# Cross-attention on 8 cores: softmax maxima laid into their rows by DMA instead of turned on TensorE, and the row scores issued one unit ahead

**Profiler page.** The page is one execution under the profiler, slowest core; times in us unless marked ns, Lnnn a source line. Parts: engine busy times, 40 slices in busy tenths (PEclk is TensorE's granted clock), DMA queues, the critical chain, the costliest instruction groups (busy, mean ns, idle before and its releaser), DMA issues.

```text
span 497.0 us, 10537 instructions; the slowest of 8 cores (493.9 to 497.0 us)
## 1 busy us (share of the span) xinstructions
PE 470.0 (95%) x4468; PEld 418.2 (84%) x4468; DVE 368.4 (74%) x405; ACT 204.0 (41%) x396; POOL 77.7 (16%) x54
## 2 busy tenths in 40 slices
PE   0899999999899999999999999999999999999992
PEld 0798989989698998989898998989898998988770
DVE  2535879787777978788777968788777968788675
ACT  3435433365334333455434333445434334443331
POOL 4303000034300000033400000033400000100312
PEclk9999999999899999999999999999999999999996
DMA  7878441748228270747428270746428470717201
GB/s 230 216 199 215 95 94 26 167 107 174 55 62 214 61 163 3 162 99 172 95 55 190 93 164 2 163 101 155 110 58 192 129 165 2 161 27 155 54 1 37
DMA packets 20478, 57.44 MB, mean 116 GB/s; under 512 B 9352, under 2 KB 9480, under 8 KB 20176
## 3 DMA queue, kind: packets, MB, share of 16 engines
q1 hardware_dynamic: 20432, 56.78, 48.8%
HBM read 18.28 MB, written 0.46 MB: 38 GB/s over the span
## 4 chain that ended last, share of the span: by engine, by line
PE 87%; DVE 6%; DMA 5%; ACT 1%; issue 1%; SPq 0%; ACTq 0%; DVEq 0%
PE ps_keys L407 15%; PE ps_rows L387 9%; PE ps_o L424 7%; PE ps_v L367 6%; PE ps_k L343 6%; PE ps_v L368 6%; PE ps_v L369 6%; PE ps_k L345 5%; PE ps_k L344 5%; DMA raw_sb<-ctxT 3%; PE ps_k L367 3%; PE ps_v L343 3%; PE ps_k L368 3%; PE ps_k L369 3%; PE ps_v L345 3%; PE ps_v L344 3%
## 5 line engine op out<-in xcount | busy, mean ns | idle before, releaser
L831 DVE TENSOR_REDUCE m_raw_sb<-ps_rows 112x1 f32<-112x1500 f32 x64 | 110.1, 1720 | 84.7 <-PE ps_rows L387 84.7
L843 DVE TENSOR_REDUCE p_sum_sb<-p_ring_sb 125x112 f32<-125x1344 f32 x61 | 156.1, 2558 | 0.0
L684 ACT ACTIVATE p_ring_sb<-ps_keys 125x448 f32<-125x448 f32 x192 | 97.6, 544 | 77.3 <-PE ps_keys L407 77.2
L407 PEld LDWEIGHTS ps_keys<-qt_sb,kk_sb 99*125 99x125 f32 x768 | 98.8, 188 | 10.2 <-ACT p_ring_sb L684 3.8
L407 PE MATMUL ps_keys<-qt_sb,kk_sb 99*125 99x112 f32 x768 | 100.9, 267 | 1.6 <-ACT p_ring_sb L684 1.6
L367 PE MATMUL ps_v<-wv_hi_sb,c_hi_sb 128*125 128x256 f32 x248 | 73.4, 296 | 0.0
L368 PE MATMUL ps_v<-wv_lo_sb,c_hi_sb 128*125 128x256 f32 x248 | 69.9, 282 | 0.0
L369 PE MATMUL ps_v<-wv_hi_sb,c_lo_sb 128*125 128x256 f32 x248 | 69.7, 281 | 0.0
L343 PE MATMUL ps_k<-c_hi_sb,wk_hi_sb 128*128 128x500 f32 x124 | 51.3, 413 | 12.7 <-ACT c_hi_sb L646 12.6
L999 POOL TENSOR_TENSOR qt_sb<-q_sb,const_sb 96x448 fp32r<-96x448 f32 x16 | 14.9, 931 | 294.9 <-PE ps_keys L407 276.0
L674 ACT CAST qt_sb<-ps_rows 3x112 fp32r<-3x112 f32 x64 | 15.3, 240 | 99.7 <-PE ps_rows L393 99.6
(11 more groups left out here) (89 smaller groups left out, 639.6 us busy)
## 6 DMA issues: line engine op xcount, KB each, us to landing
kk_sb<-k_hi_sb SPq DMA_DIRECT2D x128, 187.5 KB, 3.4
raw_sb<-ctxT SPq DMA_DIRECT2D x24, 500.0 KB, 5.9
kk_sb<-k_lo_sb SPq DMA_DIRECT2D x64, 187.5 KB, 3.3
p_ring_sb<-wvT SPq DMA_DIRECT2D x2, 512.0 KB, 11.4
p_ring_sb<-wqT SPq DMA_DIRECT2D x1, 1024.0 KB, 10.3
wo_out_sb<-woT SPq DMA_DIRECT2D x1, 1024.0 KB, 8.0
q_sb<-q_nat_sb SPq DMA_DIRECT2D x36, 28.0 KB, 1.9
p_ring_sb<-wkT SPq DMA_DIRECT2D x1, 768.0 KB, 12.5
```

The lines of the kernel that those rows point to most:

```text
L407: mm = nc.tensor.matmul(ps_keys[n % 2][0:SC, c * PW:(c + 1) * PW], kk[0:KR + 3, j, at:at + SC], q, start=True, stop=True)
L684: nc.scalar.activation(p_ring[0:SC, u % NPR, i * SH:(i + 1) * SH], ps_keys[n % 2][0:SC, 0:SH * PW].rearrange("p (c n) -> p c n", c=SH), AC ...
L831: nc.vector.tensor_reduce(m, ps_rows[0:PW, :, 0:SQ], AX.XY, ALU.max).then_inc(raw_max_ready, 1)
L843: nc.vector.tensor_reduce(p_sum[0:SC, t % 2, j], p_ring[0:SC, u % NPR].rearrange("p c n -> p n c"), AX.X, ALU.add).then_inc(sum_ready, 1)
```

**Timings so far.**

| what | value |
|---|---|
| median of 3 executions | 500.85 us (499.69 to 504.3) |
| the profiled execution's own time | 498.74 us |
| its span on the slowest core | 497.0 us (the cores: 493.9 to 497.0) |
| TensorE multiplies (PE) busy | 470.0 us, 95% |
| VectorE (DVE) busy | 368.4 us, 74% |
| ScalarE (ACT) busy | 204.0 us, 41% |
| share of TensorE in the chain that ended last | 87% |
| 64 turns of maxima on TensorE (L393) | 13.9 us busy, 218 ns each |
| TensorE waits for a maximum at a turn (L393) | 1.3 us in 2 waits |
| TensorE waits for exponentials (L407) | 1.6 us in 2 waits |
| row maxima on VectorE (L831) | 64 of 1,720 ns |
| chunk sums on VectorE (L843) | 61 of 2,558 ns |
| a DMA of keys into `kk`, issue to landing | 3.4 us |
| a DMA of query blocks (28 KB, `q_sb<-q_nat_sb`), issue to landing | 1.9 us |
| twelve issues of such query DMAs in a row, on the sync engine's queue | 8.30 us |

**Task.**

```python
Q = (hidden_states @ Wq.T + bq).reshape(B, L, NH, HD)
K = (vision_features @ Wk.T + bk).reshape(B, Vn, NH, HD)
Vv = (vision_features @ Wv.T + bv).reshape(B, Vn, NH, HD)
scores = jnp.einsum('blhd,bvhd->bhlv', Q, K) / np.sqrt(HD).astype(np.float32)
scores = jnp.where(mask, scores, -jnp.inf)
attn = jax.nn.softmax(scores, axis=-1)
ctx = jnp.einsum('bhlv,bvhd->blhd', attn, Vv).reshape(B, L, H)
x = hidden_states + ctx @ Wo.T + bo
mu = jnp.mean(x, axis=-1, keepdims=True)
var = jnp.mean(jnp.square(x - mu), axis=-1, keepdims=True)
return (x - mu) / jnp.sqrt(var + 1e-05) * ln_g + ln_b
```

**Modification.**

`turn_max` and `evict_max` are gone. In their place `lay_max` starts two DMAs from ScalarE's queue, each of which writes one column of 112 maxima as one row of `qt`. `score_rows` of unit u+1 (before: u) now opens unit u, and `score_keys` waits for the DMAs. The products that fill TensorE's waits, ScalarE's evictions and VectorE's sums are put in other places of their lists; a step's `times_v` stands behind two groups of scores. In the last step the four pairs of heads go through `times_v` together, group by group of keys, behind all scores, and the third pair's sums are made in three parts like the fourth's.

```diff
-        m3 = sb("m3", [P, 2, 3], F32R)
-        ident_r = sb("ident_r", [P, PW], F32R)
+        m2 = sb("m2", [P, 2, 2], F32R)
...
-        max_turned = sem("max_turned")
-        max_row_ready = sem("max_row_ready")
+        max_row_laid = [sem(f"max_row_laid{i}") for i in range(2)]
...
+        def last_sum(j, i):
+
+
+            return p_sum[0:SC, LAST % 2, j] if i == 0 else p_sum[0:SC, (LAST + 1) % 2, 2 * (j - 2) + i - 1]
...
                 if u:
-                    pe.wait_ge(max_row_ready, u)
+                    pe.wait_ge(raw_max_ready, u)
...
-            def turn_max(u):
-                pe.wait_ge(max_ready, u + 1)
-                nc.tensor.matmul(ps_rows[0:3, 0, 0:PW], m3[0:PW, u % 2], ident_r[0:PW],
-                                 start=True, stop=True).then_inc(max_turned, 1)
-
             def score_keys(u, i):
 
                 t, j = divmod(u, NJ)
                 n = u * NSH + i
                 if i == 0:
-                    pe.wait_ge(max_row_ready, u + 1)
+                    pe.wait_ge(max_row_laid[u % 2], 32 * (u // 2 + 1))
                 if n >= 2:
                     pe.wait_ge(exp_done, n - 1)
...
-            def times_v(t, heads=range(NJ)):
+            def times_v(t, i=None):
+
                 g = t % NG
-                pe.wait_ge(exp_done, (t * NJ + heads[-1] + 1) * NSH)
-                if heads[0] == 0:
+                if i is None:
+                    pe.wait_ge(exp_done, (t + 1) * NJ * NSH)
+                else:
+                    pe.wait_ge(exp_done, ((t + 1) * NJ - 1) * NSH + i + 1)
+                if i is None or i == 0:
                     if t:
                         pe.wait_ge(mul_ready, t)
                     if g % 2 == 0:
                         pe.wait_ge(v_ready, (t + 2) * NV)
                     elif t == LAST:
                         pe.wait_ge(v_ready, T * NV)
-                for c in range(NCH):
-                    for j in heads:
+                for c in range(NCH) if i is None else range(i * SH, (i + 1) * SH):
+                    for j in range(NJ):
                         at = g * P + 32 * j
                         nc.tensor.matmul(
                             ps_o[32 * j:32 * j + 32, 0:PW], v_sb[0:SC, c, at:at + 32],
                             p_ring[0:SC, (t * NJ + j) % NPR, c],
                             start=(c == 0), stop=(c == NCH - 1), skip_group_check=True)
 
-            def times_v_group(t, j, i):
-
-                pe.wait_ge(exp_done, (t * NJ + j) * NSH + i + 1)
-                at = t % NG * P + 32 * j
-                for c in range(i * SH, (i + 1) * SH):
-                    nc.tensor.matmul(
-                        ps_o[32 * j:32 * j + 32, 0:PW], v_sb[0:SC, c, at:at + 32],
-                        p_ring[0:SC, (t * NJ + j) % NPR, c],
-                        start=(c == 0), stop=(c == NCH - 1), skip_group_check=True)
-
             def denominators(t):
                 if t == LAST:
 
-                    for i in range(NSH):
-                        pe.wait_ge(sum_ready, t * NJ + 2 + i)
-                        mm = nc.tensor.matmul(
-                            ps_o[96:P, PW:2 * PW], ones[0:SC, 0:32],
-                            p_sum[0:SC, t % 2, 3] if i == 0 else p_sum[0:SC, (t + 1) % 2, i],
-                            start=(i == 0), stop=(i == NSH - 1), skip_group_check=True)
-                if t == LAST:
-                    pe.wait_ge(sum_ready, t * NJ + 1)
                     pe.wait_ge(tail_sum_ready, 2)
+                    for j in range(2):
+                        nc.tensor.matmul(
+                            ps_o[32 * j:32 * j + 32, PW:2 * PW], ones[0:SC, 0:32],
+                            p_sum[0:SC, t % 2, j], start=True, stop=True, skip_group_check=True)
+                    for j in range(2, NJ):
+                        for i in range(NSH):
+                            pe.wait_ge(sum_ready, t * NJ + (j - 2) * NSH + i + 1)
+                            mm = nc.tensor.matmul(
+                                ps_o[32 * j:32 * j + 32, PW:2 * PW], ones[0:SC, 0:32], last_sum(j, i),
+                                start=(i == 0), stop=(i == NSH - 1), skip_group_check=True)
                 else:
                     pe.wait_ge(sum_ready, (t + 1) * NJ)
-                for j in range(NJ - 1 if t == LAST else NJ):
-                    mm = nc.tensor.matmul(
-                        ps_o[32 * j:32 * j + 32, PW:2 * PW], ones[0:SC, 0:32],
-                        p_sum[0:SC, t % 2, j], start=True, stop=True, skip_group_check=True)
+                    for j in range(NJ):
+                        mm = nc.tensor.matmul(
+                            ps_o[32 * j:32 * j + 32, PW:2 * PW], ones[0:SC, 0:32],
+                            p_sum[0:SC, t % 2, j], start=True, stop=True, skip_group_check=True)
                 mm.then_inc(pv_done, 1)
...
             for t in range(2, LAST):
                 u = (t - 1) * NJ
-                score_rows(u)
+                score_rows(u + 1)
                 project_k(t, 0)
-                turn_max(u)
-                project_k(t, 1, range(0, 2))
                 score_keys(u, 0)
                 score_keys(u, 1)
-                project_k(t, 1, range(2, 3))
+                project_k(t, 1, range(0, 3))
                 score_keys(u, 2)
 
-                score_rows(u + 1)
+                score_rows(u + 2)
                 project_k(t, 1, range(3, 4))
+                project_k(t, 2)
+                score_keys(u + 1, 0)
+                score_keys(u + 1, 1)
                 times_v(t - 2)
                 denominators(t - 2)
-                turn_max(u + 1)
-                project_k(t, 2, range(0, 2))
-                score_keys(u + 1, 0)
-                score_keys(u + 1, 1)
-                project_k(t, 2, range(2, 3))
                 score_keys(u + 1, 2)
 
-                score_rows(u + 2)
-                project_k(t, 2, range(3, 4))
-                project_v(t, 0, 6)
-                turn_max(u + 2)
-                project_v(t, 6, 8)
+                score_rows(u + 3)
+                project_v(t, 0, 7)
                 score_keys(u + 2, 0)
                 score_keys(u + 2, 1)
-                project_v(t, 8, 10)
+                project_v(t, 7, 12)
                 score_keys(u + 2, 2)
-                project_v(t, 10, 12)
-
-                score_rows(u + 3)
+
+                score_rows(u + 4)
                 project_v(t, 12, 19)
-                turn_max(u + 3)
-                project_v(t, 19, 21)
                 score_keys(u + 3, 0)
                 score_keys(u + 3, 1)
-                project_v(t, 21, 23)
+                project_v(t, 19, 24)
                 score_keys(u + 3, 2)
-                project_v(t, 23, 24)
...
             u = LAST * NJ
-            score_rows(u)
-            project_v(LAST, 12, 18)
-            turn_max(u)
-            project_v(LAST, 18, 20)
+            score_rows(u + 1)
+            project_v(LAST, 16, 21)
             score_keys(u, 0)
             score_keys(u, 1)
-            project_v(LAST, 20, 21)
+            project_v(LAST, 21, 24)
             score_keys(u, 2)
-            score_rows(u + 1)
-            project_v(LAST, 21, 24)
+            score_rows(u + 2)
             out_product(0, 0)
             out_product(0, 1)
-            turn_max(u + 1)
-            out_product(0, 2)
             score_keys(u + 1, 0)
             score_keys(u + 1, 1)
-            out_product(0, 3)
-            score_keys(u + 1, 2)
-            score_rows(u + 2)
             times_v(LAST - 1)
             denominators(LAST - 1)
-            turn_max(u + 2)
-            out_product(1, 0)
+            score_keys(u + 1, 2)
+            score_rows(u + 3)
+            out_product(0, 2)
+            out_product(0, 3)
             score_keys(u + 2, 0)
             score_keys(u + 2, 1)
+            out_product(1, 0)
+            score_keys(u + 2, 2)
             out_product(1, 1)
-            score_keys(u + 2, 2)
-            score_rows(u + 3)
-            times_v(LAST, range(0, 3))
-            turn_max(u + 3)
+            for i in range(NSH):
+                score_keys(u + 3, i)
+            for i in range(NSH):
+                times_v(LAST, i)
+            denominators(LAST)
             out_product(1, 2)
-            score_keys(u + 3, 0)
-            score_keys(u + 3, 1)
-            score_keys(u + 3, 2)
-            for i in range(NSH):
-                times_v_group(LAST, 3, i)
-            denominators(LAST)
             out_product(1, 3)
...
-            def evict_max(u):
+            def lay_max(u):
                 t, j = divmod(u, NJ)
-                act.wait_ge(max_turned, u + 1)
-                nc.scalar.copy(qt[KR:KR + 3, t % 2, j], ps_rows[0:3, 0, 0:PW].rearrange(
-                    "p (h l) -> p h l", h=2)).then_inc(max_row_ready, 1)
-
-            def exps(u):
-                t, j = divmod(u, NJ)
+                act.wait_ge(max_ready, u + 1)
+                for s in range(2):
+                    act.dma_start(
```

(201 more changed lines are left out.)

13 lines of the change are left out of this document (2 added, 11 removed).

**Forecast.** TensorE, busy 470.0 of 497.0 us, was taken to set the end. 500.85 - 6.5 (turns) - 1 (waits) - 1.5 (last step) + 3 (stalls) is about 495; with stalls perhaps half, 494.5 us, range 489.5 to 500.5.

**Effect.** Slower: a run takes 3.2% more time than it did.

The changed kernel takes 516.12 us (median of 4, 515.99 to 516.44) against 500.27 us; the ratio is 1.032, with a 95% interval of 1.0284 to 1.0356.

What follows compares the result with a forecast made beforehand.

Steps and rivals of the forecast that it cites:

- A turn costs about 0.10 us of TensorE's stream, though it shows 0.22 us: TensorE's 64 turns of the maxima: they overlap their neighbours, so removing them saves about 0.10 us each, 6.5 us in all.
- A maximum lands 1.9 us after its issue, and a unit of lead covers that: Maxima by DMA from ScalarE: landing about 1.9 us after issue, covered by a whole unit's lead of about 7 us.
- The lead is all gain: Work opened one unit sooner: assumed without saying so, with no cost for the lead in the sum.
- The tight place is the start of a step, and 0.2 us is lost there: First key eviction of a step: TensorE arrives sooner, small packets may delay keys; 0.2 us in 14 steps, some 3 us lost.
- The 1 us that the old waits were to give back: TensorE's waits for maxima, exponentials and at the head of a turn, under 3 us together, may give back 1 us.
- ScalarE, blocked in order, delays exponentials; 0.3 us in 60 units was the strongest way to a slower kernel: ScalarE's maximum wait and 1.3 us of issues cost 18 us, ending at 510 us; slower by over 1% given 0.09.
- The last step's four pairs together give 1.5 us: Last step: fourth pair's products, 2.42 us alone, cost nothing more beside three pairs; about 2.4 us, counted as 1.5 us.
- The clock: TensorE's granted clock: the prediction has no term for it.
- The sum: Whole kernel: 500.85 - 6.5 - 1 - 1.5 + 3 is about 495 us; 494.5 us was then forecast.
- the stalls at half of 3 us: Starts of steps: the some 3 us given back to late keys may be only half of that.

**Why the prediction was wrong.**

The forecast was 494.5 us; the kernel took 516.12 us against 500.27 us. Main cause: in the three steps in which the last pieces of the next context are loaded ahead of the next step's keys, the change made TensorE depend on DMA transfers that land late while 500 KB loads are under way. These steps (3, 7 and 11 of 16) lost 8.0 of the 14.4 us that the cores lose on average by the last score. In the changed kernel the waits for DMAs there are all for keys, 5.8 us as a mean of the cores: row scores one unit ahead need the next step's keys one unit sooner, and these keys are issued right behind a context load. A second wait stands behind it and shows only when the first is gone, that for the maxima, which now come by DMA. With the maxima turned on TensorE and the keys loaded ahead of the second context piece, the three steps took 27.9 us each, as in the kernel before, and the ratio was 1.020. With either remedy alone they stayed above, on waits for keys (7.4 us in three waits with the turn alone) or for maxima (8.5 us in three waits with the keys first alone), and the ratio was 1.038 and 1.033, against 1.032 of the changed kernel. With context loads of a quarter of their size and all else as changed they took 27.6 to 28.2 us, and the ratio was 1.016.

The DMAs are not all of it. With both remedies step 1 still took 5.6 us more than before the change and steps 15 and 16 together 3.8 us more; that is what the new order of the lists costs by itself.

- *A turn costs about 0.10 us of TensorE's stream, though it shows 0.22 us.* Right. In one and the same order of work, quiet steps took 27.84 us with four turns and 27.38 us without: 0.115 us each. Over 64 turns that is 7 us, and in quiet steps it arrived.
- *A maximum lands 1.9 us after its issue, and a unit of lead covers that.* This step failed, though in the changed kernel the later keys hide most of it. The 1.9 us came from copies made with little else under way. The maxima took 2.3 us as a median and 6.0 us in the window with context loads, and up to 9.3 us on the slowest core, in step 13, where the output weights (1,024 KB) are loaded; that step lost 1.9 us. With the keys loaded first, maxima held TensorE for 5.0 us (mean of the cores) in the three steps with context loads. The Trainium skill, page "DMA: Bandwidth & Descriptors", section "Issuing engines are not separate DMA queues", says that DMAs issued by the scalar, sync or gpsimd engine run on the same 16 DMA engines and interleave. The landing times agree: a queue of its own did not keep 0.4 KB from waiting with the 500 KB.
- *The lead is all gain.* This is the step that failed where the kernel lost most. The prediction took it so without saying it, put its price at nothing, and never asked what row scores read. They read keys, and the keys' loads stand in order behind context loads in the sync engine's list. On the slowest core this cost 1.0, 2.8 and 4.3 us of waiting in three steps. The changed kernel also splits the second context piece later, so that its successor's load comes right ahead of the keys; with that split put back the waits for keys fell from 5.8 to 2.2 us (means of the cores), and waits of 5.8 us for maxima took their place.
- *The tight place is the start of a step, and 0.2 us is lost there.* The mechanism was right, and so nearly was the size: waits for exponentials in steps 2 to 14, nearly all behind the first key eviction, were 0.2 to 1.5 us, mostly 0.3 to 0.8 us, and 3.9 us in total as a mean of the cores, where the prediction counted about 3 us. Steps 2, 6 and 10 had none. The 1 us that the old waits were to give back did not come: on the slowest core those for exponentials grew from 1.6 to 12.4 us.
- *ScalarE, blocked in order, delays exponentials; 0.3 us in 60 units was the strongest way to a slower kernel.* It came true in few places and harder: waits of 1.1 to 1.4 us three times in step 1, where units are short, and 3.1 us before the last unit's scores. With the DMAs issued behind two exponentials step 1 fell from 71.3 to 67.1 us, and 1.4 us of its loss stayed, of which about 0.7 us are row scores that moved there. The issues are not the whole cause: with the maxima turned on TensorE in the same order step 1 took 71.3 us too. Between step 1 and step 15 TensorE waited for exponentials at the starts of steps and hardly elsewhere.
- *The last step's four pairs together give 1.5 us.* This gain did not come. Step 16 was 0.8 us shorter, though some 6 us of work had left it (an estimate from the rows of both kernels: three pairs' products 2.4 us, twelve V multiplies 1.4, one unit's row scores 0.7, two multiplies of the output product 0.9, four turns 0.5). The three pairs' products had filled the time in which VectorE takes the last maximum; without them, and with VectorE busy normalising the step before until just ahead of that maximum, TensorE waits 3.1 us. The wait was 2.9 us with the turn in place of the DMAs and 2.6 us with the DMAs behind the exponentials, so the late maximum is enough for most of it. The prediction had seen the last maximum and its DMA come close, but not this, nor that the clock falls behind the wait. The 48 products took 4.64 us at the lower clock, where 48 took 2.44 us before the change, so that the four pairs together cost nearly what three pairs and then one had (2.43 and 2.42 us).
- *The clock* was left out of the sum. Before, the cores had 0.4 us at the lower clock in the first 470 us, the changed kernel 12.4 us; V multiplies start 0.21 us apart at it and 0.12 us at the higher one, so that about 5 of the lost microseconds are this (an estimate from those rows, 12.4 x (1 - 0.12 / 0.21) = 5.3); they are contained in the losses of the steps above. With the turn and the keys first it was 0.9 us.
- *The sum.* Its terms give 494.85 us, and with the stalls at half of 3 us they would give 493.35 us; the 494.5 us lies between and was not worked out. The outcome does not hang on it.

Left open: with the maxima's DMAs behind the exponentials, step 1 still shows waits of 0.4, 0.8 and 1.1 us for exponentials. The new order also puts evictions of V ahead of these exponentials in ScalarE's list; that this is their cause was not tried.

**What to carry to other kernels.**

A dependency moved onto a DMA takes its latency from the busiest moment of the queues, not from a median: read times to landing in the window with the largest loads before counting on a lead. When work is brought forward, list everything it reads, and look where those loads stand in an in-order queue; curing one of two stacked waits can show no gain, as the other may fill the time. An in-order engine that waits for a value needed later should do what is needed sooner first.

**What the runs showed of the hardware.**

- A DMA of 112 elements of 4 bytes took ScalarE 0.56 us to issue (median of 128; a pair mostly 1.15 us), and 1.9 us at the least and 8.2 us at the most to land (core 1).
- The granted clock falls soon after a wait and stays low past its end. On core 3, windows around the wait of 2.8 us in step 7 (columns: length, PE, PEld, DVE, ACT, POOL busy, granted clock, DMA share, GB/s):

```profile
225.00:234.00 9.00, 9.00 (x157) 8.63 (x157) 7.86 (x10) 4.12 (x8) 4.28 (x2) 1.00 0.66 163
234.00:240.00 6.00, 3.23 (x19) 2.96 (x18) 3.08 (x2) 2.11 (x4) 2.12 (x1) 0.86 1.02 211
240.00:246.00 6.00, 6.00 (x45) 5.86 (x44) 2.90 (x4) 3.40 (x6) 1.16 (x1) 0.86 0.56 99
```

In the last row TensorE is busy without a break, and the clock is still not full. Such a wait is thus dearer than its length. The Trainium skill, page "TensorE: Matmul & The Clock Gate", section "What's actually happening", says that the throttled state is the default and that activity releases it. The rows around this wait agree, as the clock was full while TensorE was busy without a break and lower behind the wait; the start of the kernel does not show it, as the granted clock reads 1.00 from 5 to 10 us without one multiply.
